# Causal mask added by VectorE together with the row maximum, in place of a mask product on TensorE

## What was changed

The mask product is gone. Each head's scores now have their own start and stop in PSUM. VectorE runs one `tensor_tensor_reduce` a head: it reads the scores from PSUM and the mask (bf16) from SBUF, writes -(scores + mask) to `a_p` in SBUF as float32, and keeps the minimum of that, which is the negated maximum. The exponential reads `a_p` with scale -1 and writes it in place. The scores of the next unit wait for VectorE (`a_mx`) and no longer for ScalarE (`a_ex`); the wait for the transposes of the unit that used the same half of `a_p` moves from ScalarE to VectorE. ScalarE waits for one head at a time.

```diff
 def causal_scores(pe, u):
             pe.wait_ge(a_qe, u + 1)
             if u:
-                pe.wait_ge(a_ex, 2 * u)
-            nc.tensor.matmul(bank[S_BANK][:, 0:2 * T], identb[:, :], mask_c[:, 0:2, :].rearrange("p a b -> p (a b)"), start=True, stop=False)
+                pe.wait_ge(a_mx, 2 * u)
             for hl in range(2):
                 last = nc.tensor.matmul(bank[S_BANK][:, hl * T:(hl + 1) * T], a_qk[:, u % 2, 0, hl, :], a_qk[:, u % 2, 1, hl, :],
-                                        start=False, stop=hl == 1)
+                                        start=True, stop=True)
             last.then_inc(a_s, 1)
 def exponentials(act, u):
-            act.wait_ge(a_mx, u + 1)
-            if u >= 2:
-                act.wait_ge(a_t, u - 1)
             for hl in range(2):
-                nc.scalar.activation(a_p[:, u % 2, hl, :], bank[S_BANK][:, hl * T:(hl + 1) * T], ACT.Exp,
+                act.wait_ge(a_mx, 2 * u + hl + 1)
+                nc.scalar.activation(a_p[:, u % 2, hl, :], a_p[:, u % 2, hl, :], ACT.Exp, scale=-1.0,
                                      bias=a_m[:, u % 2, hl:hl + 1], accum_out=a_sum[:, u % 2, hl:hl + 1]).then_inc(a_ex, 1)
 def causal_maxima(dve, u):
             dve.wait_ge(a_s, u + 1)
+            if u == 0:
+                dve.wait_ge(s_big, 16 * BIG_LOADS)
             if u >= 2:
-                dve.wait_ge(a_ex, 2 * (u - 1))
-            nc.vector.tensor_reduce(a_m[:, u % 2, :], bank[S_BANK][:, 0:2 * T].rearrange("p (j k) -> p j k", j=2), AX_X, ALU.max, negate=True)\
-                .then_inc(a_mx, 1)
+                dve.wait_ge(a_t, u - 1)
+            for hl in range(2):
+                nc.vector.tensor_tensor_reduce(a_p[:, u % 2, hl, :], bank[S_BANK][:, hl * T:(hl + 1) * T], mask_c[:, hl, :], -1.0, -MASKED,
+                                               ALU.add, ALU.min, a_m[:, u % 2, hl:hl + 1]).then_inc(a_mx, 1)
```

## The computation

```
q = einsum('bsd,hed->bhse', x, W_Q)      # k, v alike
scores = einsum('bhse,bhme->bhsm', q, k) * scale
scores = where(causal, -1e9, scores)     # entries above the diagonal
pattern = softmax(scores, axis=-1)
z   = einsum('bhsm,bhme->bhse', pattern, v)
out = einsum('bhse,hde->bsd', z, W_O)
x   = layernorm(x + out)
```

## Baseline

| | |
|---|---|
| time, median of 2 (lowest, highest) | 201.69 us (201.4, 201.98) |
| profiled execution: time, span of its slowest core | 201.64 us, 199.8 us |
| spans of the cores, granted clock | 198.3 to 199.8 us, 0.993 to 0.999 |
| PE busy | 174.4 us (87%), 1485 instructions |
| PE weight loads busy | 127.5 us (64%) |
| DVE busy | 125.3 us (63%), 324 instructions |
| ACT busy | 101.2 us (51%), 251 instructions |
| POOL busy | 44.2 us (22%) |
| chain that ended last, by engine | PE 59%, DVE 22%, ACT 7%, issue 5%, DMA 4% |

### One profiled run, no edit

The page is one execution under the profiler, slowest core; times in us unless marked ns, Lnnn a source line. Parts: engine busy times, 40 slices in busy tenths (PEclk is TensorE's granted clock), DMA queues, the critical chain, the costliest instruction groups (busy, mean ns, idle before and its releaser), DMA issues.

```text
span 199.8 us, 3965 instructions; the slowest of 8 cores (198.3 to 199.8 us)
## 1 busy us (share of the span) xinstructions
PE 174.4 (87%) x1485; PEld 127.5 (64%) x1494; DVE 125.3 (63%) x324; ACT 101.2 (51%) x251; POOL 44.2 (22%) x104
## 2 busy tenths in 40 slices
PE   1997999787999998698899999999989998877880
PEld 1873777544555565478687879797958877443440
DVE  1079955776694657412745578768796337698873
ACT  2558742454846766234675776544234666160610
POOL 8330033684000001100101000001005055334711
PEclk9999999999999999999999999999999999999997
DMA  6999999972000006800111000000000000000000
GB/s 169 251 299 357 318 328 354 335 237 83 3 3 0 3 0 208 261 10 0 52 54 56 0 0 5 0 0 0 3 0 0 0 5 0 0 0 3 0 26 26
DMA packets 4482, 17.23 MB, mean 86 GB/s; under 512 B 752, under 2 KB 1776, under 8 KB 3696
## 3 DMA queue, kind: packets, MB, share of 16 engines
q1 hardware_dynamic: 4464, 16.99, 26.7%
HBM read 16.72 MB, written 0.26 MB: 85 GB/s over the span
## 4 chain that ended last, share of the span: by engine, by line
PE 59%; DVE 22%; ACT 7%; issue 5%; DMA 4%; POOL 1%; POOLq 0%; DVEq 0%; ACTq 0%
PE pair L1125 13%; PE pair L1138 6%; PE pair L1184 4%; PE pair L1171 3%; PE pair L325 3%; PE pair L1149 3%; PE pair L696 3%; DMA xw<-in_w 2%; DVE xw L482 2%; PE pair L728 2%; PE pair L313 2%; PE pair L684 2%; PE pair L661 2%; DMA first<-in_first 2%; PE pair L670 2%
## 5 line engine op out<-in xcount | busy, mean ns | idle before, releaser
L1125 PEld LDWEIGHTS pair<-work,big 128*128 128x128 f32 x256 | 30.4, 192 | 3.6 <-issue 2.9
L1125 PE MATMUL pair<-work,big 128*128 128x128 f32 x256 | 31.3, 275 | 0.5 <-ACT work L1190 0.5
L227 POOL TENSOR_SCALAR rstd<-mv 128x1 f32<-128x1 f32 x12 | 2.5, 208 | 98.5 <-DVE mv L223 98.4
L880 ACT ACTIVATE xw<-pair 128x512 f32<-128x512 f32 (+1 forms) x24 | 12.6, 528 | 11.4 <-PE pair L696 10.7
L1217 ACT ACTIVATE work<-pair,work 128x128 f32<-128x128 f32 x32 | 11.4, 363 | 11.8 <-DVE work L1232 11.8
L1250 DVE COPY work<-pair 128x256 f32<-128x256 f32 x16 | 6.8, 424 | 16.9 <-PE pair L1160 16.6
L959 DVE TENSOR_REDUCE work<-pair 128x4 f32<-128x640 f32 x16 | 12.8, 821 | 6.9 <-PE pair L670 6.8
L1184 PE MATMUL pair<-big,work 128*128 128x256 f32 x64 | 16.6, 381 | 0.5 <-ACT work L1224 0.5
L1138 PE MATMUL pair<-big,work 128*128 128x512 f32 x32 | 15.7, 612 | 0.0
L217 PE MATMUL pair<-warm 128*128 128x512 bf16 x57 | 13.5, 379 | 0.1
L1224 ACT COPY work<-pair 128x256 f32<-128x256 f32 x16 | 6.0, 372 | 11.9 <-PE pair L1171 11.7
(11 more groups left out here) (288 smaller groups left out, 379.3 us busy)
## 6 DMA issues: line engine op xcount, KB each, us to landing
big<-in_WQ SPq DMA_DIRECT2D x1, 2048.0 KB, 16.1
big<-in_WK SPq DMA_DIRECT2D x1, 2048.0 KB, 21.7
big<-in_WV SPq DMA_DIRECT2D x1, 2048.0 KB, 27.4
big<-in_WO SPq DMA_DIRECT2D x1, 2048.0 KB, 30.9
xw<-in_w SPq DMA_DIRECT2D x2, 1024.0 KB, 7.8
xw<-in_w SPq DMA_DIRECT2D x4, 256.0 KB, 3.2
w_in<-in_W_x SPq DMA_DIRECT2D x1, 512.0 KB, 6.8
w_in<-in_W_z SPq DMA_DIRECT2D x1, 512.0 KB, 8.0
```

The source lines that it names most:

```text
L880: nc.scalar.activation(pT[s][kind][:, m].rearrange("p g j t -> p (g j t)"), bank[weight_bank(n, k)][:, 0:8 * width], ACT.Exp) .then_inc(c_ ...
L1125: last = nc.tensor.matmul(bank[QK_BANK][:, (2 * w + hl) * T:(2 * w + hl + 1) * T], wqk_a[:, w, k, h * AE:(h + 1) * AE], a_xT[:, i, k, :], ...
```

## Expected

TensorE's product order was taken to set the causal stage's time until 142 us, VectorE holding parts after. 201.7 - 0.9 (mask products) + 0.3 (VectorE) gave about 201.1 us, 200.0 to 202.3 in 8 cases of 10.

## Measured

New time over old: 0.9962, so close to no change.

| | before | after |
|---|---|---|
| median | 201.46 us (11 runs) | 200.78 us (12 runs) |
| ratio to before, 95% interval | 1 | 0.9962 (0.9951 to 0.9973) |
| profiled execution: time, span of its slowest core | 201.64, 199.8 us | 200.51, 198.7 us |
| DVE busy, instructions | 125.3 us, 324 | 126.8 us, 372 |
| ACT busy | 101.2 us | 102.5 us |

The change makes the kernel 0.4% faster, some 0.7 us: 0.0038 x 201.46 = 0.77 us by the ratio, 0.68 us by the medians.

A forecast was written before the change was run, and what follows sets the result against it.

The forecast's parts named there:

- The main step: Causal attention until 142 us: TensorE's product order sets the time; of at most 1.8 us saved, 0.9 us comes through.
- VectorE's price: Two fused instructions replace one reduction: 0.1 to 0.25 us more a unit, +0.2 to +0.4 us in the sum.
- priced a mask product at 0.11 us: TensorE, causal stage: matmuls overlap, so the 273 ns mask product stands for 0.11 us a unit on the chain.
- How many of 16 products come through: Causal stage's 16 units: eight removals at 0.11 us each shorten the chain, 0.9 us.
- The first five units: TensorE waits for ScalarE's sum, after a transfer, ending at 112.38 us; some 0.5 us saved before only lengthens that wait.
- the other eleven units: After the first five: two or three hidden where VectorE holds the chain (142-147, 165-169 us), leaving 8 x 0.11 us.
- The exponentials were to keep their 0.36 us: ScalarE's exponentials, reading SBUF, should keep about their 0.36 us.
- The way to the slower side: Fused instruction takes 0.42 us or more a head; four or so units on VectorE's chain, +1.7 against -0.9, 202.5 us.

## Afterwards

### Why the prediction held, and where its terms were off

The forecast was 201.1 us against 201.7 before, a gain of 0.6 us, and the kernel took 200.78 us against 201.46. The measured gain of 0.7 us is the removed mask product. With that product left out of the kernel before and nothing else changed, it took 200.7 us (ratio 0.9959), and with the product put back into the changed kernel it took 201.55 us (ratio 1.0006).

The main step held: what counts is the product's place in TensorE's order, and only part of the sixteen removals comes through. That the total came out so near was luck. The gain was forecast at 0.9 us where it is 0.66 us, and VectorE's price was put into the sum at 0.3 us where it is 0.03 us, and the two errors cancel. The stated range, 200.0 to 202.3 us, would have held no gain at all as well.

- **The forecast priced a mask product at 0.11 us, and not at its row of 273 ns.** This held. The matmuls overlap, and the causal stage, 88.20 us before and 87.55 us now, got shorter by 0.65 us, about six times 0.11. The granted clock was 1.00 all through the stage in both. The Trainium skill, "VectorE: DVE Perf Modes", section "The TRN2 errata", gives a matmul as 6 cycles more than its columns at 2.4 GHz, an estimate of 109 ns for 256 columns; the trace agrees with 0.11 us.
- **How many of 16 products come through: eight were forecast, six did.** The term was mis-sized, 0.9 us against 0.66, because one wait was not seen. Behind the scores of every even unit stands the product of the values, which waits for ScalarE's copy of the head outputs out of the PSUM bank that both use. In units 2 to 12 it starts when that copy is done, 1.07 us after the weighted sum in unit 8 with and without the mask product, so these units gain nothing. With the product put back in the seven even units 2 to 14 the stage was only 0.11 us longer, all of it in unit 14 by the chain of waits, and with it put back in the other nine units 0.56 us longer. In the kernel before, the values' weight load started 0.05 us after the copy's end too, but the profile put no idle time down to this wait; the scores ended at about the same time.
- **The first five units were to lose their gain at a wait for ScalarE's sum of the last ternary weights.** Four of the five did lose it, for another reason. The wait was read from the slowest core, and in the profile before it cost 0.5 us on two of eight cores only, where the last load came late. On the others TensorE reached the products behind that wait 28.28 to 28.29 us after the stage's start, and in the changed kernel 28.15 to 28.16 us: unit 0 gains its 0.11 us. In unit 1 the product had run while the weights of the scores were loaded (0.02 us gained), in unit 3 TensorE waits for another copy of ScalarE, 0.29 us where it was 0.18 us, and in units 2 and 4 for the values' bank. Why the load is late on some cores is left open; it was late on one core in each of two of the kernels with the product put back.
- **Of the other eleven units eight were to gain, and five did:** 5, 7, 9, 13 and 14. Units 11 and 15 are hidden behind VectorE, as forecast. Units 6, 8, 10 and 12, which the forecast counted nearly all as gains, are the ones with the values' wait.
- **VectorE's price was forecast at 0.2 to 0.4 us; it is 0.03 to 0.04 us.** With the mask product put back, the stage of the changed kernel was 0.03 us longer than before; with the product left out of both, 0.04 us longer. The fused instruction takes 288 ns a head, inside the estimate of 0.28 to 0.35 us, but the pair overlaps. The next VectorE instruction starts 0.42 us after the first where it was 0.33 us: 0.09 us a unit, just under the 0.1 to 0.25 us of the forecast. It is on the chain between the two long instructions of the scan's tail and in the last unit, and there starting the first exponential after one head gives 0.06 us net. 0.09 - 0.06 leaves 0.03 us.
- **The exponentials were to keep their 0.36 us.** They take 396 ns from SBUF against 363 ns from PSUM. On the chain this cost 0.07 us in the last unit (0.89 us against 0.82 us), and it is part of the 0.03 us above. The Trainium skill, "VectorE: DVE Perf Modes", section "The TRN2 errata", has ScalarE at 224 cycles plus the columns from SBUF and at 172 plus the columns from PSUM, an estimate of 43 ns more at 1.2 GHz; the trace shows 33 ns. The totals by the same estimate, 293 and 250 ns, are about 100 ns under the rows of these exponentials, which also keep a sum, and the measurement decides.
- **The way to the slower side** needed a fused instruction of 0.42 us a head on the chain in four units. It is 0.21 us from head to head, and on the chain in two.

### What to carry to other kernels

When an instruction is taken out of an engine that is busy without a gap, ask unit by unit what the next instruction also waits for: a wait that ends about when its predecessor does can leave no idle time in the profile, and still take the whole gain when the predecessor goes. Here ten of sixteen removals were worth 0.02 us at most. Look at more than the slowest core: the late load that the forecast built on was on two of eight. A length between two fixed points of the program in the trace, the same on the undisturbed cores to a few hundredths of a microsecond, tells apart what medians with an interval of plus or minus 0.3 us cannot. It is read from one execution of each kernel, so it is to be set beside the times, and not in their place.

### What the runs showed of the hardware

- A fused add with running minimum on VectorE (128 columns, scores from PSUM, bf16 mask from SBUF, float32 to SBUF) takes 288 ns and comes with an accumulator read of 84 ns; back to back, the second starts 0.21 us after the first. The Trainium skill, "VectorE: DVE Perf Modes", section "Two Vector instructions with no wait between them", says that an operation that also writes out its accumulator is two instructions; the trace agrees.
- One exponential of 128 columns, float32, with its sum is 33 ns slower from SBUF than from PSUM (396 and 363 ns).
- A bf16 product of 256 columns between others costs TensorE 0.11 us, though its row says 273 ns. Behind a wait it cost 0.02 us (unit 1), where it ran while the next weights were loaded.
